# MetaFormer block pair on one core: the order in which the second half's gate iteration and the first expert blocks are issued

## What was changed

The diff moves calls and adds no arithmetic. On TensorE the transposes, logits and the first expert product of block 0 and the transposes of block 1 are put between the steps of the second half's iteration, and its gate products behind the logits of block 1. On VectorE the normalisation and routing of blocks 0 and 1 go between take_q and take_p in the same way; the statistics of blocks 2 and 3 are issued between routing steps. On ScalarE the gate activations of the second half come behind gelu(0, 0). The batch-norm columns on GpSimd are computed ahead of the last two roots of the trace, and the small copies made from them (b2sel, neg_shift2) and the scaling of f2 move into the first half's iteration, as does TensorE's spread that f2 needs.

```diff
--- before.py
+++ after.py
@@ -473,8 +473,6 @@
             g.memset(fsum[:, :, :], 0.0).then_inc(consts_v, 1)
             pool.wait_ge(consts_v, 3)
 
-            root_of_trace(2)
-            root_of_trace(3)
             pool.wait_ge(cols_ready, 1)
             col = lambda name: cols[:, ROW[name]:ROW[name] + KP]
             for i, n in enumerate("12"):
@@ -493,6 +491,9 @@
                 g.tensor_tensor(bn[:, 1, :], bn_t[:, 2 * i + 1, :], col("L1_ffn_be" + n), ALU.add).then_inc(bn_step, 1)
             pool.wait_ge(bn_step, 10)
             g.tensor_scalar(bn2[:, 2, :], bn2[:, 1, :], -1.0, None, ALU.mult).then_inc(bn_step, 1)
+
+            root_of_trace(2)
+            root_of_trace(3)
 
             def moe_x1(b):
 
@@ -870,6 +871,23 @@
                     s2 = bank[6][halves(j), :].rearrange("p (k n) -> p k n", n=P)[:, :, halves(j)]
                     v.tensor_tensor(f2[halves(j), :, :], f2[halves(j), :, :], s2, ALU.mult).then_inc(f2_scaled, 1)
 
+            def bias_columns():
+
+                dve.wait_ge(bn_step, 11)
+                dve.wait_ge(own_zero, 1)
+                for half in range(2):
+                    flat = b2sel[halves(half), :, :, :].rearrange("p k s e -> p (k s e)")
+                    step = 2 * E + 2
+                    for part in range(2):
+                        first = E * part + half
+                        v.tensor_copy(flat[:, first:first + (KP - 1) * step + 1:step], bn2[halves(half), 1, :]).then_inc(b2_sel, 1)
+
+            def shift_columns():
+
+                for half in range(2):
+                    for two in range(2):
+                        v.tensor_copy(neg_shift2[halves(half), :, two], bn2[halves(two), 2, :]).then_inc(neg_shift_dup, 1)
+
             def x1_gated(b):
                 dve.wait_ge(gate_ready, 1)
                 gx = blk(xn, 0).rearrange("p (i t) c -> p i t c", t=T)
@@ -910,16 +928,19 @@
             take_q(0, 2)
             take_q(1, 1)
             traces(2)
+            traces(3)
             take_p(0, 2)
             take_p(1, 1)
             normal(2)
             take_q(0, 3)
             take_q(1, 2)
+            bias_columns()
             apply_third(0)
             take_p(1, 2)
+            shift_columns()
             apply_fourth(0)
             take_q(1, 3)
-            traces(3)
+            scale_f2()
             apply_third(1)
             normal(3)
             apply_fourth(1)
@@ -930,51 +951,38 @@
             take_p(2, 0)
             x1_gated(0)
             take_p(3, 0)
+            x1_added(0)
+            moe_stats(0)
+            moe_sub(0)
             take_q(2, 1)
-            x1_added(0)
             take_q(3, 1)
+            for t in range(T2):
+                moe_stat(1, t)
+            moe_mult(0)
+            moe_aggr(1)
             take_p(2, 1)
             take_p(3, 1)
-            scale_f2()
-            moe_stats(0)
+            moe_sub(1)
             take_q(2, 2)
             take_q(3, 2)
-            moe_sub(0)
+            moe_mult(1)
+            route(0, 0, 2)
             take_p(2, 2)
             take_p(3, 2)
+            route(0, 1, 2)
             take_q(2, 3)
             take_q(3, 3)
+            route(0, 2)
             apply_third(2)
             apply_third(3)
+            moe_aggr(2)
             apply_fourth(2)
             apply_fourth(3)
-            moe_mult(0)
+            route(1, 0, 3)
             gate_rows(2)
             gate_rows(3)
-            moe_stats(1)
-            moe_sub(1)
-            moe_mult(1)
-
-
-            dve.wait_ge(bn_step, 11)
-            dve.wait_ge(own_zero, 1)
-            for half in range(2):
-                flat = b2sel[halves(half), :, :, :].rearrange("p k s e -> p (k s e)")
-                step = 2 * E + 2
-                for part in range(2):
-                    first = E * part + half
-                    v.tensor_copy(flat[:, first:first + (KP - 1) * step + 1:step], bn2[halves(half), 1, :]).then_inc(b2_sel, 1)
-
-            for half in range(2):
-                for two in range(2):
-                    v.tensor_copy(neg_shift2[halves(half), :, two], bn2[halves(two), 2, :]).then_inc(neg_shift_dup, 1)
-
-            for part in range(3):
-                route(0, part)
-            moe_stats(2)
-            for part in range(2):
-                route(1, part)
-            moe_stats(3)
+            route(1, 1, 3)
+            moe_aggr(3)
             for b in range(NB - 1):
                 if b == 0:
                     route(1, 2)
@@ -1225,17 +1233,19 @@
                 s.activation(xs_ffn[:, b, :], bank[2 + b % 2][:, :], ACT.Copy).then_inc(ffn_T_copied, 1)
 
             evac_x(0)
+            evac_x(1)
+            tanh(0)
+            c_copy(0)
+            gelu(0, 0)
             gate_relu(2)
             gate_relu(3)
             gate_tanh(2)
             gate_tanh(3)
             gate_out(2)
             gate_out(3)
-            evac_x(1)
-            tanh(0)
-            c_copy(0)
             for b in range(NB):
-                gelu(b, 0)
+                if b:
+                    gelu(b, 0)
                 if b == 0:
                     tanh(1)
                 if b + 2 < NB:
@@ -1431,6 +1441,11 @@
             third(0)
             square(1, 3)
             fourth(0)
+            pe.wait_ge(bn_step, 10)
+            pe.wait_ge(conv_wTs, 2)
+            for k in range(KP):
+                last = t.transpose(bank[6][:, P * k:P * (k + 1)], rep(bn2[:, 0, k:k + 1], 1, P), ident[:, :])
+            last.then_inc(s2_spread, 1)
             gram(3)
             third(1)
             gate_conv1(0)
@@ -1451,26 +1466,6 @@
                                 wdT[:, d, :, :].rearrange("p o c -> p (o c)"),
                                 wcT[:, d, :], start=True, stop=True)
             last.then_inc(conv_v, 1)
-            square(2, 1)
-            square(3, 1)
-            pe.wait_ge(bn_step, 10)
-            for k in range(KP):
-                last = t.transpose(bank[6][:, P * k:P * (k + 1)], rep(bn2[:, 0, k:k + 1], 1, P), ident[:, :])
-            last.then_inc(s2_spread, 1)
-            cube(2, 1)
-            cube(3, 1)
-            square(2, 2)
-            square(3, 2)
-            cube(2, 2)
-            cube(3, 2)
-            square(2, 3)
-            square(3, 3)
-            third(2)
-            third(3)
-            fourth(2)
-            fourth(3)
-
-
             def moe_x(b):
                 pe.wait_ge(moe_normed, b + 1)
                 wait(pe, tok_T_copied, b)
@@ -1589,25 +1584,40 @@
                         last = t.transpose(o[:, i, u], cvs[:, b % 2, i, u, :], ident[:, :])
                 last.then_inc(mix_back_done, 1)
 
+            square(2, 1)
+            square(3, 1)
+            cube(2, 1)
+            cube(3, 1)
             pe.wait_ge(f2_scaled, 2)
             moe_x(0)
+            square(2, 2)
+            square(3, 2)
+            pe.wait_ge(conv_vs, 1)
+            pe.wait_ge(router_ready, 2)
+            moe_logits(0)
+            cube(2, 2)
+            cube(3, 2)
+            moe_x(1)
+            square(2, 3)
+            square(3, 3)
+            third(2)
+            third(3)
+            pe.wait_ge(w_moe, W_MOE)
+            pe.wait_ge(conv2_tanh, 2)
+            moe_first(0, 0)
+            fourth(2)
+            fourth(3)
+            moe_c(0)
+            moe_logits(1)
             gate_conv1(2)
             gate_conv1(3)
             gate_conv2(2)
             gate_conv2(3)
-            pe.wait_ge(conv_vs, 1)
-            pe.wait_ge(router_ready, 2)
-            moe_logits(0)
             gate_spread(2)
             gate_spread(3)
-            moe_x(1)
-            pe.wait_ge(w_moe, W_MOE)
             pe.wait_ge(conv2_tanh, 4)
-            moe_first(0, 0)
             moe_first(0, 1)
             pe.wait_ge(gate_ready, 4)
-            moe_c(0)
-            moe_logits(1)
             for b in range(NB):
                 if b:
                     moe_first(b, 0)
```

## The program it belongs to

```python
# layer 0, gate: x = x + y * ln_c(x)
cov = einsum('bcm,mn,bdn->bcd', xs, I_hat, xs)        # 64x64 per image
normA = einsum('bii->b', cov); A = cov / normA
ZY = 0.5 * (I3 - A); Y = A @ ZY; Z = ZY
for _ in range(1, 4):                                 # the root iteration
    ZY = 0.5 * (I3 - Z @ Y); Y = Y @ ZY; Z = ZY @ Z
ZY = 0.5 * Y @ (I3 - Z @ Y)
y = mean(ZY * sqrt(normA), axis=-1)                   # one value per channel
y = sigmoid(conv2(relu(conv1(y))))                    # on a 1x1 map
# layer 0, experts: tokens = ln_t(t), t = t + moe(tokens)
probs = softmax(tokens @ router_w.T); rw, re = top_k(probs, 2); rw = rw / rw.sum()
combine = zeros((N, 8)).at[arange(N)[:, None], re].set(rw)
out = tokens
for e in range(8):
    h = gelu(tokens @ w1[e] + b1[e])
    out = out + combine[:, e:e+1] * (h @ w2[e] + b2[e])
# layer 1: x = x + conv(ln_c(x)), eight shifted 64x64 products and one more
# layer 1, experts: per expert relu(bn1(x @ W1)), relu(bn2(h @ W2)), h @ Wo, weighted by
# w = softmax(mean(x, axis=0) @ Wr + br)
```

## Baseline

| what | value |
|---|---|
| median of 3 runs | 357.83 us |
| the profiled execution's own time | 353.21 us |
| span of the profile | 351.4 us |
| PE busy | 289.0 us (82%) |
| DVE busy | 225.5 us (64%) |
| ACT busy | 155.0 us (44%) |
| POOL busy | 131.7 us (37%) |
| granted TensorE clock, mean | 0.922 |
| chain that ended last | PE 47%, DVE 20%, DMA 10%, issue 9%, POOL 7% |

### Profiler output for the unedited kernel

One profiled execution on the slowest core, in us unless ns is written; L12 is line 12 of the kernel. 1 busy time (PEld: TensorE's weight loads), 2 busy tenths in 40 slices (PEclk: granted clock), 3 DMA queues, 4 the chain that ended last, 5 costly groups with the idle time before them and its releaser, 6 DMA issues.

```text
span 351.4 us, 9430 instructions
## 1 busy us (share of the span) xinstructions
PE 289.0 (82%) x3821; PEld 185.8 (53%) x3821; DVE 225.5 (64%) x689; ACT 155.0 (44%) x290; POOL 131.7 (37%) x148
## 2 busy tenths in 40 slices
PE   0567797865499889886988989985889999999994
PEld 0456686743276656663655656653444444444442
DVE  6965347477867798667678699564344555655553
ACT  1785230113245565454463545532525454444550
POOL 7424172462988653500013299975046000000000
PEclk9999969656589999999899999995889999999999
DMA  7322000000976886686680000000000000001001
GB/s 227 83 64 64 4 2 2 2 2 5 223 170 160 181 200 162 157 213 152 144 194 2 2 2 3 2 1 0 3 0 2 32 32 29 2 32 33 32 23 38
DMA packets 16903, 23.53 MB, mean 67 GB/s; under 512 B 8052, under 2 KB 12700, under 8 KB 16860
## 3 DMA queue, kind: packets, MB, share of 16 engines
q1 hardware_dynamic: 16860, 22.94, 26.5%
HBM read 20.57 MB, written 2.36 MB: 65 GB/s over the span
## 4 chain that ended last, share of the span: by engine, by line
PE 47%; DVE 20%; DMA 10%; issue 9%; POOL 7%; SPq 4%; ACT 2%; DVEq 0%; POOLq 0%
PE pair L1681 8%; PE pair L1694 8%; PE pair L1669 8%; DMA c_dram<-cT 5%; PE pair L1578 5%; POOL ln_rstd L570 3%; DMA xs_ffn<-c_dram 3%; DVE scaled L825 3%; PE pair L1343 2%; PE pair L1353 2%; PE pair L1531 2%; DMA hid<-c_dram 2%; DVE stats L724 1%; PE pair L1320 1%; PE pair L1706 1%
## 5 line engine op out<-in xcount | busy, mean ns | idle before, releaser
L1070 DVE SCALAR_TENSOR_TENSOR hid<-pair,neg_shift,ln_x 128x512 f32<-128x512 f32 x64 | 45.1, 746 | 39.2 <-PE pair L1681 39.2
L1281 ACT ACTIVATE hid<-pair,bn 128x1024 f32<-128x1024 f32 x32 | 38.5, 1203 | 43.3 <-PE pair L1669 43.2
L1196 ACT ACTIVATE pair<-pair,cols 128x512 f32<-128x512 f32 x64 | 39.6, 657 | 35.5 <-PE pair L1504 35.5
L570 POOL TENSOR_TENSOR ln_rstd<-ln_var,neg_half 128x8 f32<-128x8 f32 x16 | 26.4, 1657 | 52.7 <-DVE ln_var L847 52.7
L1504 PE MATMUL pair<-xs,w1f 64*64 64x256 f32 x512 | 37.7, 415 | 3.9 <-DVE scaled L825 3.8
L1531 PE MATMUL pair<-scaled,w 64*64 64x256 f32 x512 | 35.8, 383 | 0.0
L1694 PE MATMUL pair<-hid,fo 64*64 64x256 f32 x512 | 34.2, 383 | 0.6 <-DVE hid L1070 0.6
L1669 PE MATMUL pair<-xs_ffn,f1f 64*64 64x512 f32 x256 | 34.5, 610 | 0.0
L1681 PE MATMUL pair<-hid,f 64*64 64x512 f32 x256 | 34.2, 605 | 0.0
L1578 PE MATMUL pair<-xp,vconv 64*64 64x256 f32 x512 | 32.4, 400 | 0.0
L1694 PEld LDWEIGHTS pair<-hid,fo 64*64 64x64 f32 x512 | 19.0, 135 | 20.4 <-issue 14.7
(11 more groups left out here) (203 smaller groups left out, 517.2 us busy)
## 6 DMA issues: line engine op xcount, KB each, us to landing
xs_ffn<-c_dram SPq DMA_DIRECT2D x32, 256.0 KB, 5.7
hid<-c_dram SPq DMA_DIRECT2D x32, 256.0 KB, 5.9
out_dram<-x SPq DMA_DIRECT2D x8, 256.0 KB, 2.8
x<-in_x_dram SPq DMA_DIRECT2D x3, 512.0 KB, 7.2
x<-in_x_dram SPq DMA_DIRECT2D x2, 256.0 KB, 2.9
w1f<-in_L_ffn_w_dram SPq DMA_DIRECT2D x2, 128.0 KB
w<-in_L_ffn_w_dram SPq DMA_DIRECT2D x2, 128.0 KB
f1f<-in_L_ffn_W_dram SPq DMA_DIRECT2D x2, 128.0 KB
```

The source lines that it names most:

```text
L570: g.tensor_tensor(ln_rstd[:, st, b % 2, :], ln_var[:, st, b % 2, :], neg_half[:, 0:T2], ALU.pow).then_inc(ln_rstd_ready[st], 1)
L1070: v.scalar_tensor_tensor(out=hid2[:, n % 2, u, :].rearrange("p (j n) -> p j n", j=2), in0=h, scalar=neg_shift2[:, k, u:u + 1], in1=w, op0= ...
L1196: s.activation(h, h, ACT.Gelu, bias=cols[:, e:e + 1]).then_inc(hidden_gelu, 1)
L1281: s.activation(hid1[:, n % 2, :, :], pair_of("layer1", n)[:, :, :], ACT.Relu, scale=bn1[:, 0, k:k + 1], bias=bn1[:, 1, k:k + 1]).then_inc( ...
```

## Forecast, written ahead of the run

VectorE's chain from block 0's input to the first scaling was taken to bound the start of the expert blocks: 37.5 us become 30, scaling 7 us earlier, 6.8 us off 357.83, giving 351.0 us; range 346.8 to 355.2.

## Measured

New time over old: 0.9654, so faster.

The changed kernel takes 344.66 us, the median of 10 runs (342.34 to 353.27); the kernel before takes 357.67 us, the median of 10 runs in the same comparison (353.17 to 360.58). The ratio is 0.9654 with a 95% interval of 0.9594 to 0.9714, so 3.5% or 12.4 us off. The profiled execution of the changed kernel took 345.75 us, that of the kernel before 353.21 us. The first lies 1.1 us over its median and the second 4.5 us under its own, so the two traces differ by only 7.4 us. Three traces further down (of the small work alone, of the copies late and the second of the kernel before) are of executions in which TensorE stood at the low clock for 10 us and more ahead of 58 us and whose time is over that of their fellows; where they are compared ahead of the gating of block 0, their clock is told.

What follows compares the result with a forecast made beforehand.

Steps and rivals of the forecast that it cites:

- the direction: Whole kernel: faster by over 1% at 0.77, within 1% at 0.17, slower at 0.06.
- the ramp: Start of the expert blocks, 60 to 90 us, neither working engine full; first scaling of hidden values claimed 7 us earlier.
- the stretches ahead of it: Everything before block 0 has its input at 55.63 us; no gain was counted there.
- The step that failed: Start of the estimate: block 0's input at 55.63 us kept as a fixed point, with no gain before it.
- the sum: Block 0's input to first scaling: 37.5 us become 30, about 22 of VectorE work and some 8 of waits.
- The end of the first half: First half's iteration: VectorE idles 1.20 us at a time, room for the moved copies and f2 scaling; no gain counted.
- The small work: Copies to b2sel and neg_shift with their gaps, 3.5 us of VectorE, plus f2's scaling, moved off the path; work 26 to 22.
- The rival that was named: Stretched second iteration keeps TensorE's clock low, delays second half's gates and block 4; fills 4 us later, 362 us; slower 0.06.
- The base of the sum: Profile times of the kernel before: input at 55.63 us, first scaling at 93.13, 37.5 us between them.
- the low clock of the ramp: TensorE between 60 and 90 us, granted 0.63, read as roughly its lower level; waits for it there were expected to remain.

Runs made afterwards that it cites:

- the small work alone: Kernel before with only batch-norm columns, third trace, b2sel and neg_shift copies, f2 scaling and its spread moved earlier; block order kept: 347.37 us, ratio 0.9686.
- the copies late: Kernel before with the eight copies to b2sel and neg_shift issued behind block 0's second scaling: 357.19 us against 357.42, no ratio.
- the second of the kernel before: Unchanged kernel before, profiled a second time: 363.67 us in one run.

## Looking back

### Why the prediction was wrong: the direction and the ramp held, the stretches ahead of it did not stand still

The change made the kernel 12.4 us faster (ratio 0.9654). The prediction was 6.8 us, 351.0 us in a range from 346.8 to 355.2, and the measured 344.66 us lies below it. The main cause of the gain is that VectorE waits less on the chain that leads to the first scaling of hidden values. From the first apply_third (the first write of cvec, in the first half's iteration) to that scaling the trace of the kernel before has 52.26 us and two traces of the changed kernel 41.01 and 41.02 us. Of the 11.25 us between them 8.3 are idle time of VectorE (18.56 us before, 10.30 after) and 3.0 its work, mostly the copies to b2sel, which took 2.65 us in this stretch before and stand ahead of it now. Its waits for TensorE fell from 11.9 to 8.6 us, those for GpSimd's rstd from 1.9 to 0.2, and those for ScalarE's gate values from 4.2 to 0.7, since routing steps are now issued where it had nothing else to do. The last of these, before and then after (total us, times, longest):

```profile
DVE gspread L713 <- ACT g L1126: 4.2, 3, 2.8
```

```profile
DVE gspread L714 <- ACT g L1134: 0.7, 1, 0.7
```

By stretch the 11.25 us are 2.9 to the gating of block 0, 2.2 from there to its addition and 6.2 to the first scaling. The prediction had only the last of the three. The 1.2 us between 11.25 and the measured 12.4 are within the interval of the ratio.

- **The ramp was sized nearly right, and its times in part by luck.** The prediction took the 37.5 us from the addition of block 0 to the first scaling and made 30 of it: 22 us of VectorE's work and 8 us of waits, the 8 by estimate. Measured are 31.34 and 31.35 us, with 23.9 us of work and 7.5 us idle (27.4 and 10.1 before, where it took 26 us of work). It expected the gates of block 0 to be copied out near 76.5 us and the scaling near 86; they came at 76.70 and 84.61. The first of these is luck: the stretch began 2.4 us earlier than assumed, and the gates left 23.4 us behind its start instead of 21. And the granted clock of 0.63 between 60 and 90 us, read as roughly the lower level, is a mean of stretches at both: 0.50 from 68 to 80 us, 0.99 from 66 to 68.
- **The step that failed: all that lies ahead of 55.63 us was taken as unchanged.** The addition of block 0 was the fixed start of the sum, but the diff moves it too. In the kernel before it stood behind take_q of group 2, for which VectorE waited 1.86 us for TensorE; in the changed kernel it follows the gating directly. It comes 1.58 us behind the gating's start instead of 3.78: 2.2 us that the sum did not have. With the stretch ahead of the gating, which follows, 5.1 us went uncounted, and the forecast missed by 6.3.
- **The end of the first half was put at nothing, and is 2.9 us shorter.** The prediction looked there only for room for the small work in VectorE's idle slots, and found it rightly. But the trace of the last group (traces(3)) moved ahead with it, and TensorE's last gram no longer waits 0.97 us for it. From the first apply_third to the gating three traces without the move have 10.98, 10.97 and 10.98 us, and three with it 8.09, 8.10 and 8.82. A fourth trace with it, of the kernel in which the small work alone was moved, has 12.60 us at a granted clock of 0.53 between 44 and 56 us, and one without it, at 0.52, has 12.59: in those two traces the move gives nothing. Most of the difference is clock: between 44 and 56 us TensorE was granted 0.72 before and 1.00 after, and the gram, the third, the fourth and two squares took 5.79 us together before and 3.73 after (the rows below). With four idle transposes put in that gap and nothing else changed the stretch was 9.53 us.
- **By itself a gain there did not last.** The idle transposes alone left the kernel where it was, a ratio of 1.0006 (0.995 to 1.006), since the way from the gating to the first scaling grew by what they won (42.65 us against 41.28).
- **The small work was worth more than its own time.** The sum took 4 us of work off for the copies and the scaling of f2 together. Moving it alone gave a ratio of 0.9686 (0.960 to 0.977), and moving it without the copies 0.9842 (0.977 to 0.992), where VectorE's 0.86 us for f2 would give 0.998. In the trace, the second half's iteration is 2.0 us shorter without the scaling of f2 and its spread, more than double the 0.86. A part of that is clock again: TensorE was granted 1.00 there instead of 0.66, and 32 products took 1.15 us instead of 1.99.
- **The rival that was named did not come.** The stretched iteration was to keep TensorE at the low clock and delay block 4. The clock between 60 and 90 us was 0.70, against 0.63 before. The second half's gates did come later, copied out at 83.69 against 74.25 us, and GpSimd waited 3.82 us for them, but the end did not move: from the first scaling to the end of the span are 259.4 and 256.1 us, against 258.3 before.
- **The base of the sum was one lucky trace.** Its rows are of an execution 4.5 us under the median of its kernel. Its first apply_third, at 40.87 us, was 1.6 us or more earlier than in every other trace (42.4 us and later), in a stretch that the change hardly touches.

TensorE in the first half's end, timeline of the kernel before and then of the kernel after (start, duration, count; L1331 and L1341 are the gram):

```profile
43.49 1.53 PE L1331 MATMUL pair<-xT 128*64 128x64 f32 x32 [0.97 <-DVE trace L667]
44.95 1.02 PE L1362 MATMUL pair<-Qm,Pm 64*64 64x1 f32 x16
...
46.23 1.02 PE L1371 MATMUL pair<-cvec,Qm 64*64 64x1 f32 x16
...
47.32 1.11 PE L1343 MATMUL pair<-Pm 64*64 64x65 f32 x16
...
48.40 1.11 PE L1343 MATMUL pair<-Pm 64*64 64x65 f32 x16
```

```profile
45.76 1.15 PE L1341 MATMUL pair<-xT 128*64 128x64 f32 x32
46.84 0.63 PE L1372 MATMUL pair<-Qm,Pm 64*64 64x1 f32 x16
...
47.73 0.63 PE L1381 MATMUL pair<-cvec,Qm 64*64 64x1 f32 x16
...
48.34 0.66 PE L1353 MATMUL pair<-Pm 64*64 64x65 f32 x16
...
48.96 0.66 PE L1353 MATMUL pair<-Pm 64*64 64x65 f32 x16
```

That the low clock of the ramp by itself cost the time is not borne out: with six idle products in TensorE's gaps the clock was 1.00 instead of 0.67 for 10 us of the ramp, and the way from the gating to the first scaling took 41.09 us against 41.28.

These rows of the tile b2sel bear on why the copies took 3.5 us where they stood (count, then the shortest, median and longest duration in ns), first in the kernel before and then in the changed one:

```profile
L966 DVE COPY b2sel<-bn x4: 153/694/1249, 77.4 to 79.9; 64x4 f32<-64x4 f32 x4
```

```profile
L883 DVE COPY b2sel<-bn x4: 151/159/169, 42.3 to 42.7; 64x4 f32<-64x4 f32 x4
```

and this is GpSimd in the kernel before at the same time (start and duration):

```profile
76.85 1.72 POOL L504 TENSOR_TENSOR xn<-xn,gate 128x512 f32<-128x512 f32 x1
...
78.65 1.26 POOL L506 TENSOR_TENSOR x<-x,xn 128x512 f32<-128x512 f32 x1
```

A copy of four elements a partition took up to 1.25 us beside a GpSimd operation of 1.26 us, and 0.16 us where GpSimd was free. The Trainium skill, in "SBUF — State Buffer", section "Who interferes with whom", says that a VectorE copy in a two-port mode and a GpSimd operation take one shared pair of SBUF ports in turn, each for its whole instruction; these rows agree, with a longest copy as long as the GpSimd operation beside it. That the copies ran in a two-port mode is not shown by any row.

What stays open: moved alone, the small work gave 11.3 us by the ratio and the order of the blocks 10.0, while both together gave 12.4. Between the gating and the first scaling the traces have 4.7, 5.5 and 8.4 us. The lower ends of the intervals of the two halves, 8.2 and 6.4 us, are above what the traces show for them, so a part of each half's gain in the timed runs is not located, and the two halves overlap there. The timed executions of before were granted 0.891 to 0.914 in that comparison and those of the halves 0.912 to 0.945, so the clock may have a share that these traces do not price. That the early trace of the last group alone makes the first half's end shorter was not tried apart from the move of f2 and of GpSimd's batch-norm columns.

### What to carry to other kernels

When a diff moves calls, look for each mark of the sum whether the diff moves that mark as well; here the start of the sum had itself come 2.2 us closer to what precedes it, and another 2.9 us lay in a stretch that was only checked for room. Look at taking small operations out of a chain even if their own time is small: with one of 0.86 us and its input of 0.65 us gone, an iteration was 2.0 us shorter. And where runs of one kernel differ by 2%, see where the profiled one lies in them before reading a total from it.

### What the runs showed of the hardware

- Copies of 64x4 elements took 0.15 to 0.17 us with GpSimd idle and up to 1.25 us beside GpSimd's 128x512 operations.
- The granted clock differed between executions over the same instructions. Between 30 and 40 us the first trace of the changed kernel was granted 0.82 and the second 1.00, and the first had its first apply_third 1.0 us later.
- More activity on TensorE raised its clock for a while (0.72 to 0.86 between 44 and 56 us with four transposes, 0.67 to 1.00 between 76.5 and 86.5 us with the products) and the chain to the first scaling took as long as before (52.18 and 52.06 us against 52.26); in the second stretch VectorE was busy 8.63 of the 10 us.
